# Another order of the steps on four engines of a vision block kernel

### What is the reference?

```python
x = _L0_conv_ref(x, ...)   # norm, attention in shifted 8x8 windows (4 heads), projection; norm, gelu MLP of 256
x = _L1_conv_ref(x, ...)   # left * sum(right) * gate, output projection, norm of (out + x)
t = x.reshape(32, 1024, 64)
t = t + softmax(n @ n.T) @ n                      # n = norm(t); stage attend
t = t + _L2_ffn_ref(norm(t), ...)                 # 32 experts, each pools its 8 tokens of largest softmax
t = t + softmax(q @ k.T / sqrt(128)) @ v          # q, k, v projections of norm(t); stage qkv
t = t + _L3_ffn_ref(norm(t), ...)                 # each token goes to the best 2 of 8 experts; stage route
```

### What does the change do?

The tables of the tensor, vector, scalar and gpsimd engines are permuted. Every step is still there once, and the table of sync is the same. The diff below is cut to the start, to the passage from blocks to attend, and to the pooled experts.

```diff
 ORDER = {
     "tensor": """
         setup: feed 0, feed 1
-        blocks: norm 0 3
+        blocks: norm 0 3, norm 0 4, norm 0 7, norm 1 3
         setup: feed 2
-        blocks: norm 0 4, norm 0 7, norm 1 3, norm 1 4, score 0 0, score 0 1, shift 0 0, score 0 2, turn 0 0, shift 0 1
-        blocks: norm 1 7, score 0 3, shift 0 2, shift 0 3, turn 0 1, norm 2 3, weigh 0 0, weigh 0 1, turn 0 2, turn 0 3
-        blocks: norm 2 4, weigh 0 2, weigh 0 3
-        setup: feed 3, feed 4
-        blocks: norm 2 7, merge 0 0
+        blocks: norm 1 4, score 0 0, score 0 1, shift 0 0, turn 0 0, shift 0 1, score 0 2, turn 0 1, score 0 3
+        blocks: shift 0 2, norm 1 7, weigh 0 0, norm 2 3, weigh 0 1, turn 0 2, shift 0 3
+        setup: feed 3
+        blocks: turn 0 3, norm 2 4, weigh 0 2, weigh 0 3
+        setup: feed 4
+        blocks: norm 2 7, merge 0 0, score 1 0, score 1 1, merge 0 1, shift 1 0, turn 1 0, shift 1 1, score 1 2
+        blocks: score 1 3, turn 1 1, weigh 1 0, shift 1 2, weigh 1 1, norm 3 3, turn 1 2, shift 1 3, norm 3 4, turn 1 3
+        blocks: weigh 1 2
...
-        blocks: merge 2 0, wide 1 8, merge 2 1, turn 3 0, score 3 2, score 3 3, gate 1 0, gate 1 1, shift 3 2, weigh 3 0
-        blocks: shift 3 3, turn 3 1, gate 1 2, turn 3 2, turn 3 3, weigh 3 1, gate 1 3, weigh 3 2, weigh 3 3, gate 1 4
-        blocks: wide 2 3, wide 2 4, wide 2 5, gate 1 7, gate 1 8, wide 2 6, wide 2 7, merge 3 0, wide 2 8, merge 3 1
-        blocks: gate 2 0
+        blocks: wide 0 3, weigh 1 3, wide 0 4, wide 0 5, norm 3 7, merge 1 0, merge 1 1, wide 0 6, wide 0 7, score 2 0
+        blocks: shift 2 0, score 2 1, wide 0 8, turn 2 0, shift 2 1, score 2 2, gate 0 0, turn 2 1, score 2 3, gate 0 1
+        blocks: weigh 2 0, shift 2 2, shift 2 3, weigh 2 1, gate 0 3, gate 0 2, gate 0 4, turn 2 2, wide 1 3, score 3 0
+        blocks: score 3 1, turn 2 3, wide 1 4, weigh 2 2, weigh 2 3, gate 0 7, wide 1 5, gate 0 8, wide 1 6, wide 1 7
+        blocks: merge 2 0, shift 3 0, shift 3 1, wide 1 8, merge 2 1, turn 3 0, score 3 2, score 3 3, shift 3 2
+        blocks: gate 1 0, gate 1 1, turn 3 1, gate 1 2, gate 1 3, weigh 3 0, shift 3 3, turn 3 2, gate 1 4, weigh 3 1
+        blocks: turn 3 3, wide 2 3, weigh 3 2, weigh 3 3, gate 1 7, wide 2 4, gate 1 8, wide 2 5, wide 2 6, merge 3 0
+        blocks: wide 2 7, merge 3 1, wide 2 8, gate 2 0, gate 2 1
         attend: near 0 4
-        blocks: gate 2 1, gate 2 2, gate 2 3, gate 2 4, wide 3 3, wide 3 4, wide 3 5
-        attend: score 0 0
-        blocks: wide 3 6, wide 3 7, gate 2 7, gate 2 8
-        attend: score 0 1
-        blocks: wide 3 8
...
+        blocks: wide 3 3, wide 3 4, wide 3 5, gate 2 3, wide 3 6, gate 2 2, wide 3 7, gate 2 4
+        attend: score 0 0, score 0 1
+        blocks: wide 3 8, gate 2 7, gate 2 8
...
-        pool: hidden 0, expert 0, diagonal 0, spread 0, spread 1, norm_turn 2, norm_turn 3, logits 1 0, logits 1 1
-        qkv: norm 0 5, proj 0 0, proj 0 1, proj 0 2, proj 0 3, norm 1 5, range 0 0, proj 1 0, proj 0 4, range 0 1
-        qkv: range 0 2, row 0 0, row 0 1, proj 1 1, score 0 0, range 0 3, proj 1 2, score 0 1, row 0 2, range 0 4
-        qkv: proj 1 3, row 0 3, weigh 0 0, score 0 2, score 0 3, range 0 5
...
+        attend: weigh 3 4, weigh 3 5, weigh 3 6, weigh 3 7
+        pool: expert 0, diagonal 0, spread 0, spread 1, norm_turn 2, norm_turn 3
+        qkv: norm 0 5
+        pool: logits 1 0, logits 1 1
+        qkv: proj 0 0, proj 0 1, proj 0 2, norm 1 5, proj 0 3, proj 1 0, proj 0 4, range 0 0, range 0 1, row 0 0
...
     """,
     "vector": """
         setup: start
-        blocks: start, norm 0 0, norm 0 1
-        setup: scale, bias
-        blocks: norm 1 0, norm 0 3
-        setup: join
-        blocks: norm 1 1
-        setup: take 0, take 1, take 2
-        blocks: norm 2 0
+        blocks: start, norm 0 0
+        setup: scale
+        blocks: norm 0 1
+        setup: join, take 0
+        blocks: norm 1 0
+        setup: take 1
+        blocks: norm 1 1, norm 0 3
+        setup: bias
         pool: weights 0
-        blocks: norm 2 1, norm 0 4, norm 1 3
...
         attend: far 0 0
-        blocks: windows 3 0, windows 3 1, gate 1 4, gate 1 5
+        blocks: windows 3 1, gate 1 7, gate 1 8, last 1 0
         attend: far 0 2
-        blocks: gate 1 7, wide 2 4, gate 1 8, last 1 0, wide 2 5, last 1 1, wide 2 6, wide 2 7, merge 3 0, wide 2 9
-        blocks: merge 3 1, wide 3 0, gate 2 0, wide 3 1, gate 2 1
-        attend: far 1 0, near 0 4, far 1 2
...
+        blocks: wide 2 4, last 1 1, merge 3 0, wide 2 5, merge 3 1, wide 2 6, wide 2 7, wide 3 0, wide 3 1, wide 2 9
+        blocks: gate 2 0
+        attend: near 0 4
+        blocks: gate 2 1
+        attend: far 1 0
+        blocks: wide 3 4
+        attend: far 1 2
...
-        pool: max 0, norm_sum 2, prob 0, top 0, norm_sumsq 2, rest 0, mask 0, turn 0
-        attend: low 3 3, low 3 4
...
-        pool: hidden 0, norm_sum 3, norm_sumsq 3, expert 0, diagonal 0, norm_apply 3, add 0
+        pool: expert 0, norm_sum 3, diagonal 0, norm_sumsq 3, add 0
...
         pool: max 1
-        qkv: proj 0 0, proj 0 1, proj 0 2, proj 0 3, norm 1 5, range 0 0
+        qkv: proj 0 0, proj 0 1, norm 1 5
         pool: prob 1
-        qkv: range 0 1, proj 1 0, proj 0 4, row 0 0, row 0 1, range 0 2, proj 1 1
-        pool: top 1, rest 1
-        qkv: range 0 3, proj 1 2, row 0 2
+        qkv: proj 0 2, proj 0 3
+        pool: top 1
+        qkv: range 0 0, proj 1 0, proj 0 4, row 0 0, range 0 1
+        pool: rest 1
+        qkv: range 0 2, proj 1 1, row 0 1
         pool: mask 1
...
     "scalar": """
-        setup: start, more
-        blocks: norm 0 0, norm 0 2
-        pool: load 1, load 0
+        setup: start
+        pool: load 0, load 1
+        blocks: norm 0 0
+        pool: weights 0
         setup: take 0, take 1
-        blocks: norm 1 0
+        pool: weights 1
+        blocks: norm 0 2, norm 1 0, norm 0 4
+        setup: more
+        blocks: norm 1 2
+        pool: load 2, weights 2
+        blocks: norm 0 7, norm 2 0
         setup: take 2
-        pool: weights 0
-        blocks: norm 0 4, norm 1 2, norm 2 0
-        pool: load 2
-        blocks: norm 0 7
-        pool: weights 1, weights 2
-        blocks: norm 1 4, norm 2 2
-        pool: load 3, load 4
-        blocks: shift 0 0, shift 0 1
+        blocks: norm 1 4
...
     "gpsimd": """
-        blocks: start, norm 0 1, norm 0 2, norm 1 1, norm 1 2, norm 2 1, norm 2 2, norm 3 1, windows 0 1, norm 3 2, wide 0 1
-        blocks: wide 0 2, windows 1 1, wide 0 9, wide 1 1, wide 1 2, gate 0 6, windows 2 1
+        blocks: start, norm 0 1, norm 0 2, norm 1 1, norm 1 2, norm 2 1, norm 2 2, windows 0 1, norm 3 1, norm 3 2
+        blocks: wide 0 1, wide 0 2, windows 1 1, wide 0 9, wide 1 1, wide 1 2, gate 0 6, windows 2 1, last 0 1, last 0 2
+        blocks: wide 1 9, last 0 3, wide 2 1, wide 2 2, gate 1 6
         pool: weights 8
-        blocks: last 0 1, wide 1 9, last 0 2, last 0 3, wide 2 1, wide 2 2, windows 3 1, gate 1 6
-        attend: far 0 3, far 0 6
-        blocks: last 1 1, last 1 2
-        attend: near 0 2
-        blocks: wide 2 9, last 1 3, wide 3 1, wide 3 2
-        attend: far 1 3, far 1 6, near 1 2
-        blocks: gate 2 6, wide 3 9
+        blocks: windows 3 1
+        attend: far 0 3, far 0 6, near 0 2
+        blocks: last 1 1, wide 3 1, wide 2 9, wide 3 2, last 1 2, last 1 3
+        attend: far 1 3, far 1 6
+        blocks: gate 2 6
+        attend: near 1 2
         pool: weights 9
```

More of the change, by code:

```diff
@@ L2131 @@
[L2131 to L2135, removed]
@@ new lines @@
+        pool: turn 0
+        attend: score 3 7
+        pool: gather 0
+        attend: weigh 3 1, weigh 3 2, weigh 3 3
+        pool: hidden 0
+        attend: weigh 3 4, weigh 3 5, weigh 3 6, weigh 3 7
[3 more added lines that the diff above has]
+        qkv: proj 0 0, proj 0 1, proj 0 2, norm 1 5, proj 0 3, proj 1 0, proj 0 4, range 0 0, range 0 1, row 0 0
+        qkv: proj 1 1, range 0 2, row 0 1, score 0 0, range 0 3, proj 1 2, score 0 1, range 0 4, proj 1 3, row 0 2
@@ L2185 @@
[L2185 to L2189, removed]
@@ L2193 @@
         route: turn 0 0
-        qkv: range 3 5, weigh 3 0, weigh 3 1, row 3 4, row 3 5, range 3 6, score 3 4, score 3 5, range 3 7
+        qkv: row 3 4, range 3 5, score 3 3, score 3 4, range 3 6, weigh 3 0, weigh 3 1, row 3 5, range 3 7
         route: turn 1 0
[L2196 to L2201, removed]
@@ L2219 @@
+        setup: join, take 0
[3 more added lines that the diff above has]
+        setup: bias
+        pool: weights 0
+        blocks: norm 0 4, norm 1 3, norm 2 0
+        pool: weights 1
+        blocks: norm 2 1, score 0 0
+        setup: take 2
+        blocks: score 0 1, norm 1 4, norm 3 0, score 0 2, score 0 3
+        pool: weights 2, weights 3
+        blocks: windows 0 0, norm 2 3
         setup: pairs
-        blocks: norm 2 3
-        pool: weights 3
@@ L2222 @@
-        blocks: windows 0 0, norm 3 1
```

(170 more changed lines are left out.)

191 lines of the change are left out of this document (96 added, 95 removed).

### What did one profiled run look like?

How to read it: one execution, slowest core, us unless ns; L and a number is a source line. 1 busy time by engine, 2 the same in 40 slices (tenths; PEclk the granted TensorE clock), 3 DMA queues, 4 the chain that set the end, 5 groups by cost and what they waited for, 6 DMA issues and landing times.

```text
span 409.0 us, 10342 instructions; the slowest of 8 cores (402.8 to 409.0 us)
## 1 busy us (share of the span) xinstructions
PE 308.9 (76%) x4264; PEld 217.3 (53%) x4264; DVE 321.1 (79%) x584; ACT 284.0 (69%) x479; POOL 239.8 (59%) x189
## 2 busy tenths in 40 slices
PE   1448687777774687899999845678999699996671
PEld 1225445454544335586886742257877578883310
DVE  5698747968757664786879877899899998969896
ACT  1456549879584388779977823655977678895995
POOL 7552423164977737669771123133579699796794
PEclk9999969999998659999999965889999999999988
DMA  7624132400300100111010000001000000000011
GB/s 172 187 63 100 46 90 56 129 1 2 105 3 2 25 2 2 34 46 27 2 27 3 20 22 0 19 8 27 16 4 14 2 9 8 3 2 2 2 52 51
DMA packets 8649, 14.16 MB, mean 35 GB/s; under 512 B 2516, under 2 KB 3865, under 8 KB 8602
## 3 DMA queue, kind: packets, MB, share of 16 engines
q1 hardware_dynamic: 6572, 8.74, 8.5%
q10 hardware_dynamic: 2030, 4.76, 4.2%
HBM read 7.33 MB, written 1.05 MB: 20 GB/s over the span
## 4 chain that ended last, share of the span: by engine, by line
PE 41%; DVE 23%; ACT 16%; POOL 8%; issue 5%; DMA 3%; SPq 3%; ACTq 1%; DVEq 0%
PE banks L1154 5%; DVE a_nmax L1660 4%; ACT f_mixed_s L2052 4%; POOL f_mixed_s L2079 3%; DVE work_xc L84 3%; DMA su_bias_f<-in_rpb_dram 3%; PE banks L1140 3%; PE banks L1141 2%; ACT a_ex L1084 2%; PE banks L1797 2%; PE banks L138 2%; DVE work_sum L78 2%; DVE work_xT L149 2%; PE banks L1824 2%; SPq L478 2%
## 5 line engine op out<-in xcount | busy, mean ns | idle before, releaser
L103 POOL TENSOR_TENSOR work_rstd<-work_ss,nhalf 128x8 f32<-128x8 f32 x28 | 48.6, 1735 | 58.2 <-DVE work_ss L97 58.2
L1732 POOL TENSOR_TENSOR a_prl<-a_pr,a_prh 128x896 f16<-128x896 f32 x32 | 60.4, 1904 | 31.9 <-ACT a_prh L1712 31.9
L124 POOL TENSOR_TENSOR work_hl<-work_xn,work_hl 128x504 f16<-128x504 f32 (+1 forms) x18 | 21.1, 1172 | 37.0 <-ACT work_hl L116 37.0
L1707 ACT ACTIVATE a_pr<-banks 128x1024 f32<-128x1024 f32 x32 | 32.3, 1020 | 14.5 <-PE banks L1826 13.9
L1660 DVE TENSOR_REDUCE a_nmax<-banks 128x1 f16<-128x1024 f32 x32 | 39.1, 1223 | 3.1 <-PE banks L1797 2.4
L1084 ACT ACTIVATE a_ex<-banks,shift 128x1024 f32<-128x1024 f32 x32 | 34.5, 1109 | 8.2 <-PE banks L1141 7.2
L1824 PE MATMUL banks<-a_qx,a_kh 128*128 128x128 f16 x256 | 31.8, 222 | 2.4 <-DVE a_qm L1664 2.4
L1826 PE MATMUL banks<-a_qm,a_kl 128*128 128x128 f16 x256 | 31.8, 222 | 0.0
L1712 ACT ACTIVATE a_prh<-a_pr 128x896 f16<-128x896 f32 x32 | 29.6, 947 | 0.5
L1049 DVE TENSOR_TENSOR a_exl<-a_ex,a_exh 128x1024 f16<-128x1024 f32 x20 | 27.7, 1418 | 2.6 <-ACT a_exh L1091 2.6
L91 ACT ACTIVATE work_sq<-work_xc 128x512 f32<-128x512 f32 x28 | 17.5, 627 | 17.2 <-DVE work_xc L84 17.0
(11 more groups left out here) (265 smaller groups left out, 1134.8 us busy)
## 6 DMA issues: line engine op xcount, KB each, us to landing
staged<-in_experts_dram ACTq DMA_DIRECT2D x8, 256.0 KB, 4.4
staged<-in_experts_dram ACTq DMA_DIRECT2D x4, 512.0 KB, 4.3
tokens<-in_x_dram SPq DMA_DIRECT2D x4, 256.0 KB, 8.6
bl_km<-qk_high SPq DMA_DIRECT2D x32, 32.0 KB, 2.0
a_xTb<-work_xT SPq DMA_DIRECT2D x8, 128.0 KB, 2.3
out_dram<-tokens SPq DMA_DIRECT2D x4, 256.0 KB, 2.4
bl_qg<-qk_high SPq DMA_DIRECT2D x12, 64.0 KB, 2.3
bl_km<-const_mask_rows_dram SPq DMA_DIRECT2D x8, 64.0 KB, 5.2
```

The lines of the kernel that those rows point to most:

```text
L103: nc.gpsimd.tensor_tensor(w["rstd"], w["ss"], nhalf, ALU.pow).then_inc(ln["rstd"], 1)
L1707: nc.scalar.activation(pr[:, g % RING], ps_s[:, g % 2], ACT.Exp).then_inc(exped, 1)
L1732: nc.gpsimd.tensor_tensor(prl[:, r], pr[:, r, 0:P * SPLIT], prh[:, r], ALU.subtract).then_inc(low, 1)
```

### How long did it take before?

| what | value |
| --- | --- |
| time, median of 3 runs | 409.87 us |
| span of the profiled execution, slowest core | 409.0 us (all cores: 402.8 to 409.0 us) |
| busy: TensorE matmul, VectorE | 308.9 us (76%), 321.1 us (79%) |
| busy: ScalarE, GpSimd | 284.0 us (69%), 239.8 us (59%) |
| chain that ended last, by engine | TensorE 41%, VectorE 23%, ScalarE 16%, GpSimd 8%, issue 5%, DMA 3% |

### What did the forecast say?

The kernel was taken as bound by different engines in turn, with the sum of work unchanged and only idle time able to move. 409.9 + 1.5 - 2.5 - 2 gives 406.9, say 407 us, range 399.5 to 413.

### What happened to the run time?

The kernel now needs 1.1% less time.

| | before | after |
| --- | --- | --- |
| time, median of 20 runs each | 410.76 us | 406.5 us |
| ratio | | 0.9894, 95% interval 0.9867 to 0.9921 |
| span of the profiled execution, slowest core | 409.0 us | 402.4 us (all cores: 399.7 to 402.4 us) |
| busy TensorE matmul / VectorE | 308.9 / 321.1 us | 304.2 / 316.8 us |
| busy ScalarE / GpSimd | 284.0 / 239.8 us | 283.9 / 245.6 us |

The new order is 1.1%, or 4.3 us, faster. The medians of times hold all executions; ratios and averages over cores leave out those in which the cores of a die ran at a lower clock and longer (one of after took 422.36 us).

A forecast was written before the change was run, and what follows sets the result against it.

The forecast's parts named there:

- The third term: 240 to 280 us: next attention's projections start before the second logits, top-8 steps spread among them; about 2 us back.
- The second term: 120 to 160 us: image 3's second norm stands behind image 2's last GpSimd steps; reordering gains 2 to 3 us.
- The first term: Start: expert pieces ahead delay ScalarE's first normed-image cut from 11.16 to about 17 us; net loss 1 to 2 us.
- the strongest way to the slower side: Start: expert loads land late behind the images, first image 5 us later, loss stays; with half the gains 412.5 us.
- The step that put nothing on the later order: 280 to 360 us: VectorE is busy over 36 of each 40 us, so the order can win little.

### Why was the prediction right, and where its steps were not?

The prediction was 407 us, from a time before of 409.87 us; the measured time is 406.5 us, 1.1% below before. Its sum had three terms: a loss of 1 to 2 us at the start, a gain of 2 to 3 us in the passage from blocks to attend, and a gain of 2 us where TensorE runs at a low clock behind the pooled experts. Behind 280 us it expected next to nothing. One term of the three held, a gain stood where it expected none, and that the sum came out near the time is luck.

**The main cause.** The whole gain is made behind 205 us, in two parts of about 2 us each. With the old order for the first 205 us and the new one behind it the kernel took 0.9895 of before, as much as the whole change (0.9894).

The first part is that both of the pooled experts' choices of tokens come earlier. With the new order only from 205 to 265 us, where both stand, the kernel took 0.9929 (0.9887 to 0.997) of before: 2.9 us by this ratio, 2.1 us by the mean span of all cores. The parts do not gain alone: the first choice's stretch 0.9989 (0.9943 to 1.0036), the second's 1.0035 (0.9994 to 1.0076). The trace says why. The experts' results of images 2 and 3 are needed by all later work on those images, and from their addition to the end the old later order took 107.5 to 107.7 us on nearly every core, however late it came. Moved ahead alone, the second choice delays the first rows of the next attention by 3.4 us on the same engines and those results come no sooner (112.9 us after the last step of the blocks, as in before); with the first choice moved ahead too, they come at 110.8 us.

The second part is the order behind 265 us. It takes 105.7 us from that addition to the end instead of 107.6. Alone it makes the addition 4.3 us later and the kernel slower (1.0058, 1.0019 to 1.0098); behind both choices it adds its 1.9 us. The ratios do not tell this apart (0.9929 and 0.9895, each within the other's interval), but the mean span of all cores does: 2.1 us gained without it, 4.4 us with it, each with a standard error of about 0.35 us.

**The third term** was right in place and size, 2 us forecast and 2.1 us in the trace, but not in its mechanism. It had the next attention's projections start before the second choice's logits. In the new table only the turning of the normed images does; on VectorE it is the other way round, and the choice's steps stand ahead of projections and rows. That the loss of clock is the reason is not shown either. TensorE's granted clock from 240 to 280 us was 0.72 on the slowest core of before and 0.76 on that of after, and on cores of median span it was 0.50, the lower of its two levels (1.2 GHz), from 240 to 250 us in both kernels. With the first choice's stretch alone, five cores had the lower level for some 20 us between 225 and 270 us, where six cores of before had it for 27 us, and none of them had the experts' results sooner. TensorE did 4.5 us more work from 240 to 280 us (29.58 against 25.05 us), while VectorE, busy 34.9 against 34.2 us, remained the fuller engine.

**The second term failed.** The prediction put 2 to 3 us on GpSimd's table, where it read last steps of image 2 ahead of image 3's second norm. Those steps, 5.1 us together, are one of attend, one of image 2's MLP and the last step of image 1. The norm's input came late in before too: the sum of squares that it waits for began at 133.37 us and took 0.69 us, while GpSimd began the norm at 134.83 us, so at most 0.8 us was to be had from GpSimd there. The MLP of image 3 was added only 0.6 us earlier after, and leaving out the new order of all of the first 205 us cost nothing.

**The first term failed in its size, and also in what it costs.** The prediction had the first cut of the normed image at about 17 us and the net loss at 1 to 2 us. The cut ran at 20.51 us, since the first piece of expert weights, issued at 4.32 us, landed only at 17.1 us, while much else was loading; in before it was issued at 11.17 us and landed at 17.5 us, so the early issue won 0.4 us. The first keys and queries came 3.9 us late. But nothing of that reached the end. With the old start put back under the new order the kernel took 0.9878 (0.9812 to 0.9945) of before, not told apart from 0.9894, and the keys and queries of image 3, the last, were cut at 68.1 us with either start. In the 40 us behind the late start VectorE did 32.56 us of work instead of 28.67, and TensorE 32.70 instead of 29.88 (on the slowest core of each kernel, at a granted clock of 1.00 after and 0.91 before). So the strongest way to the slower side, a first image 5 us late with a loss that stays, half came true: late by 3.9 us, with no loss left.

**The step that put nothing on the later order failed.** The prediction held that from 280 to 360 us little could be won, as VectorE was busy over 36 us of each 40 there. The order behind 265 us was worth 1.9 us once both choices were early, about as much as the third term, and 1.2 us of that lie ahead of the last row maximum, at about 355 us. Which of its steps give it is not known.

Terms one and two, +1.5 and -2.5 us, were both wrong and together left -1 us where the runs show none; the third, -2 us, was right in size; and the later order, put at nothing, gave about 2 us. The forecast difference was 3 us and the measured one 4.3 us. The times themselves are closer than that, as before measured 410.76 us beside it and not 409.87.

### What carries over to other kernels?

In a table of steps on in-order engines, look for the result that all later work of some data waits for (here the experts' sum of two images) and bring forward the whole chain that leads to it. A single link moved ahead only trades places with other work on the same engines. Test a new order by splicing it with the old one at points where all tables have the same steps behind them: 0.9989 and 1.0035 for two parts and 0.9929 for both say that such parts don't add, and a splice where they have not (1.0183 here, with 6.4 us of buffer clearing put at the cut) measures its own seam. Count from a step that all later work waits for: the part behind it repeated to 0.2 us on most cores, while the time at which cores got there spread over several us. A loss at the start counts only if it is still there at the first point where the engines are kept waiting by something else.

### What did the runs show of the hardware?

A load issued early landed late, while many others were loading. The 256 KB pieces of weights took 4.1 us from issue to landing by the median of the first 60 us, and up to 13.3 us at the start; this is the view of the weights' buffer after:

```profile
L1414 ACTq DMA_DIRECT2D staged<-in_experts_dram x6: 472/484/1094, 4.3 to 60.0; - x6
...
  ACT w L1419: 12.5, 2
...
DMA to landing us min/median/max: 3.6/4.1/13.3
```

ScalarE waited 12.5 us in two waits for them. Issued 6.9 us earlier than in before (4.32 against 11.17 us), the first of them was not used before 17.12 us: 12.8 us from issue to landing, where it took 6.3 us in before.

The same VectorE subtraction of two 64x1024 tensors took 2.72 us in before and 1.21 us after (L1322). GpSimd was at work beside it in the first case only; the timelines of both engines, before and after:

```profile
268.94 2.72 DVE L1322 TENSOR_TENSOR f_mask<-f_prob,f_rest 64x1024 f32<-64x1024 f32 x1
268.69 1.89 POOL L1732 TENSOR_TENSOR a_prl<-a_pr,a_prh 128x896 f16<-128x896 f32 x1 [0.50 <-ACT a_prh L1712]
```

```profile
264.23 1.21 DVE L1322 TENSOR_TENSOR f_mask<-f_prob,f_rest 64x1024 f32<-64x1024 f32 x1
265.39 1.88 POOL L1732 TENSOR_TENSOR a_prl<-a_pr,a_prh 128x896 f16<-128x896 f32 x1 [15.13 <-ACT a_prh L1712]
```

In before GpSimd's operation began at 268.69 us and ended at 270.58; VectorE's began at 268.94 and ended at 271.66, 1.08 us behind it, nearly as if it had started only then. In after VectorE's ended at 265.44, as GpSimd's began. The Trainium skill, "SBUF — State Buffer", section "SBUF: two separate sides", has the port pair that the two engines share as an exclusive lock: whichever starts first keeps it for the whole instruction, and a VectorE operation with two inputs in on-chip memory waits there for a GpSimd operation that reads it. The trace agrees, with 2.72 against 1.21 us. The step count is the same in both kernels, so 1.5 us of VectorE's time here depended on nothing but where the step stood. By itself it did not reach the end: with only the second choice's stretch in the new order the subtraction took 1.21 us too, and the kernel did not gain (1.0035). And the new order pays elsewhere: the first choice's product of two such tensors (L1332) took 2.06 us after and 1.21 us before.
